# Two packed table transfers, GpSimd on the rest of weight piece 1, and the first step's products ordered by operand parts

## The chip, the cores and the metric

The kernel runs on 8 cores of one Trainium2 chip. Each core computes 4 of the 32 sequences and exchanges nothing with the others. The metric is device time in microseconds (us) of the slowest core. Times inside a run are counted from the first instruction of the core that is shown.

## The reference

One layer of a perceiver: cross attention, a selective scan, and self attention with a mixture of experts, each added to its input. The change lies in the cross attention's first step and in how tables are loaded; what is computed there is this:

```python
q = (x @ wq).reshape(B, L, NUM_HEADS, HEAD_DIM)
k = (x @ wk).reshape(B, L, NUM_KV_HEADS, HEAD_DIM)
v = (x @ wv).reshape(B, L, NUM_KV_HEADS, HEAD_DIM)
q = rms_norm(q, q_norm_w)
k = rms_norm(k, k_norm_w)
k_ctx = (h_ctx_kv @ wk_ctx).reshape(B, T, NUM_KV_HEADS, HEAD_DIM)
v_ctx = (h_ctx_kv @ wv_ctx).reshape(B, T, NUM_KV_HEADS, HEAD_DIM)
k_ctx = rms_norm(k_ctx, k_norm_w)
q = q * cos + rotate_half(q) * sin
k = k * cos + rotate_half(k) * sin
```

Here `x` is the normalised input. Scores, softmax, values and the output projection follow, then the scan, the self attention and the experts.

## The kernel before

**Layout.** A core has 256 tokens in two tiles of 128 rows. Weights come as pieces of 128 x 1024 floats (512 KB) into a ring of 12 slots. Every piece is split in two before use: `round` (ScalarE, line 110) writes its leading part to `w_high`, and `rest` (line 115) writes what is left to `w_low`. A product is then three matmuls (line 126): high x high, high x low, low x high. The set `POOL_RESTS` names the pieces whose `rest` GpSimd makes; VectorE makes the others. Activations are split in the same way: `x_split` fills `XT` and `context_split` fills `CT`, the high part by ScalarE and the low part by VectorE.

**Cross attention.** It has 8 steps, one for each of 4 head groups and 2 token tiles. Step 0 uses piece 0 (query weights) and piece 1 (key, value and context weights), step 1 uses pieces 2 and 3. Products of the steps go to the two PSUM banks `J0` and `J1` in turn, in the order q(0) in `J1`, ctx(0) in `J0`, kv(0) in `J1`, q(1) in `J0`, ctx(1) in `J1`, kv(1) in `J0`. A bank is refilled when ScalarE and VectorE have read it. Of q, VectorE writes the rope products `t1` and `t2` (lines 526 to 529), then ScalarE takes the squares (line 398). Then GpSimd adds the two products (line 686), makes the root (lines 675 and 677) and scales (line 681). Of ctx, ScalarE takes squares and copies the values (line 413), then VectorE multiplies the keys (line 541). Of kv, ScalarE squares first, then VectorE does the rope. TensorE transposes q and k (lines 760 and 767), ScalarE and VectorE copy them out (lines 423 and 556), and TensorE makes the scores (line 780). VectorE takes the maxima, ScalarE the exponentials (line 431) and the normalised probabilities (line 437), TensorE transposes these (line 789), and so on.

**Order.** Every engine runs a list written by hand and waits on semaphores. So an instruction that waits holds all that stands behind it on its engine. SyncE issues the transfers in this order: the first tile of `x`, piece 0, the first half of the context, piece 1, the tables `cos`, `sin`, `qnorm` and `knorm` (64 KB each, the last two spread to 128 partitions by the transfer), pieces 2 and 3, the second tile of `x`, the second half of the context, pieces 4 to 11, then eight small tables of the later stages (`load_tables`), and then further pieces as ring slots come free. VectorE waits for all four tables at one semaphore and then makes `cosw` and `sinw` from them (lines 629 to 631), which the rope of q(0) needs. GpSimd also makes the roots of the layer norm of the second token tile (`deviation(1)`, lines 663 and 665), behind all of `norms(0)`; VectorE's `normalise_tokens(1)` (line 513) waits for it and stands ahead of `k_copy(0)` (line 556), for which the first scores wait.

## Time and profile before

| | us |
|---|---|
| median of 3 runs (lowest, highest) | 314.17 (313.26, 315.67) |
| the profiled execution, its time | 314.69 |
| its span on the slowest core, core 2 | 312.9 |
| spans of its 8 cores | 308.1 to 312.9 |

| engine | busy us (share of the span) |
|---|---|
| PE, matmuls | 265.2 (85%) |
| DVE | 193.7 (62%) |
| ACT | 175.3 (56%) |
| POOL | 166.5 (53%) |

The profile shows one execution on its slowest core. PE is TensorE, DVE VectorE, ACT ScalarE, POOL GpSimd and SP SyncE. In a row of the timeline the first number is the start, the second the length, and the bracket tells how long the engine sat idle before and what ended that.

### The profile page before, as it was taken

The numbers are of one execution on the slowest core, as the hardware profiler recorded it, in microseconds if no ns is written. First come the engines' busy times: TensorE is split into PE (matmuls) and PEld (weight loads), VectorE is DVE, ScalarE is ACT, GpSimd is POOL, SyncE is SP. The second block draws the span as 40 slices with busy tenths as digits, with TensorE's granted clock in tenths as the row PEclk, the third lists the DMA queues.
The fourth block names the chain that finished last, engine by engine and source line by source line (L and its number), as shares of the span: only waits on it lengthen the run. The fifth ranks groups of instructions, "written<-read, shape, count | busy, mean of one in ns | idle before, by whom it ended". The sixth has DMA issues, their size and how long they took to land. (4 is left out here: it accounts for less than half of the span.)

```text
span 312.9 us, 5574 instructions; the slowest of 8 cores (308.1 to 312.9 us)
## 1 busy us (share of the span) xinstructions
PE 265.2 (85%) x1922; PEld 243.1 (78%) x1922; DVE 193.7 (62%) x429; ACT 175.3 (56%) x542; POOL 166.5 (53%) x186
## 2 busy tenths in 40 slices
PE   4639797989999696776876899999998699999995
PEld 4429686878888585564655799999998699999994
DVE  2567767767767537997996444444445345767672
ACT  2363967867867675855520255555555256666631
POOL 3077676977876531456553057777665205443432
PEclk9756999999999899695557999999999999999999
...
GB/s 155 269 319 256 81 168 69 108 154 62 68 134 104 32 69 69 1 2 0 0 0 2 0 69 2 137 117 103 101 101 103 153 0 161 194 160 145 2 0 36
DMA packets 11708, 28.98 MB, mean 93 GB/s; under 512 B 2368, under 2 KB 4672, under 8 KB 11456
## 3 DMA queue, kind: packets, MB, share of 16 engines
...
q14 instruction: 12, 0.10, 0.1%
q10 hardware_dynamic: 144, 0.07, 0.1%
...
## 5 line engine op out<-in xcount | busy, mean ns | idle before, releaser
L110 ACT ACTIVATE w_high<-w_raw 128x1024 fp32r<-128x1024 f32 (+1 forms) x53 | 50.2, 951 | 6.3 <-DMA w_raw<-w_attn_dram 6.3
L115 POOL TENSOR_TENSOR w_low<-w_raw,w_high 128x1024 fp32r<-128x1024 f32 (+1 forms) x22 | 49.1, 2232 | 7.6 <-ACT w_high L110 6.7
L115 DVE TENSOR_TENSOR w_low<-w_raw,w_high 128x768 fp32r<-128x768 f32 (+1 forms) x31 | 38.8, 1255 | 7.4 <-ACT w_high L110 7.4
L1546 POOL TENSOR_TENSOR me_HH<-me_hw,me_HH 128x256 fp32r<-128x256 f32 x25 | 22.2, 886 | 37.8 <-ACT me_HH L1448 37.7
L126 PE MATMUL xa_J<-w_high,xa_XT 128*128 128x512 f32 (+1 forms) x64 | 21.7, 390 | 7.6 <-DVE w_low L115 2.9
L126 PE MATMUL sa_J<-sa_HT,w_high 128*128 128x256 f32 x128 | 24.9, 292 | 0.9 <-DVE sa_HT L1241 0.9
L1285 POOL TENSOR_TENSOR sa_PR<-sa_PR,sa_rinv 128x256 f32<-128x256 f32 x16 | 9.8, 615 | 27.6 <-DVE sa_rinv L1218 27.6
L947 ACT ACTIVATE ss_decay<-si_dt,A 128x126 f32<-128x126 f32 x64 | 19.6, 391 | 7.5 <-POOL si_dt L263 4.7
L1069 PE MATMUL ss_Y<-ident,ss_cs 128*128 128x128 f32 x64 | 17.2, 425 | 7.2 <-POOL ss_cs L1036 7.2
L1036 POOL TENSOR_TENSOR ss_cs<-ss_cy 128x256 f32<-128x256 f32 x14 | 14.4, 1030 | 16.2 <-DVE ss_cy L983 16.2
L996 DVE TENSOR_TENSOR_SCAN ss_state<-ss_decay,ss_bx 128x512 f32<-128x512 f32 x16 | 21.7, 1354 | 2.1 <-POOL ss_bx L1025 2.1
L126 PE MATMUL me_ACC<-w_high,me_HH 128*128 128x256 f32 x100 | 22.4, 287 | 0.2
L1069 PEld LDWEIGHTS ss_Y<-ident,ss_cs 128*128 128x128 f32 x64 | 13.5, 300 | 10.1 <-POOL ss_cs L1036 10.0
L1448 ACT ACTIVATE me_HH<-me_hw 128x256 fp32r<-128x256 f32 x25 | 10.5, 419 | 18.7 <-DVE me_hw L1513 18.3
L126 PEld LDWEIGHTS sa_J<-sa_HT,w_high 128*128 128x128 f32 x128 | 19.8, 191 | 1.1 <-DVE sa_HT L1241 1.1
L126 PEld LDWEIGHTS xa_J<-w_high,xa_XT 128*128 128x128 f32 x64 | 12.5, 205 | 9.9 <-DVE xa_XT L518 3.2
L1175 ACT ACTIVATE sa_PR<-sa_S,sa_nmax 128x128 f32<-128x128 f32 x32 | 11.5, 365 | 14.1 <-DVE sa_nmax L1213 14.1
L126 PE MATMUL me_G<-me_HT,w_high 128*128 128x256 f32 x100 | 19.0, 284 | 0.4 <-issue 0.4
L398 ACT ACTIVATE xa_sq<-xa_J 128x128 f32<-128x128 f32 x56 | 14.8, 294 | 7.6 <-DVE xa_t L529 5.1
L126 PE MATMUL me_U<-me_HT,w_high 128*128 128x256 f32 x100 | 18.9, 282 | 0.0
L1513 DVE TENSOR_TENSOR me_hw<-me_C,me_hu 128x256 f32<-128x256 f32 x22 | 9.3, 425 | 15.1 <-PE me_C L1575 15.0
L126 PE MATMUL sa_J<-sa_HT,w_low 128*128 128x256 f32 x64 | 18.2, 284 | 0.0
...
## 6 DMA issues: line engine op xcount, KB each, us to landing
w_raw<-w_attn_dram SPq DMA_DIRECT2D x28, 512.0 KB, 4.5
...
```

The lines of the kernel that those rows point to most:

```text
L110: act.activation(self.part(HI, j), self.raw(j), ACT.Copy).then_inc(self.rounded, 1)
L115: engine.tensor_tensor(self.part(LO, j), self.raw(j), self.part(HI, j), ALU.subtract).then_inc(self.ready(j)[0], 1)
L126: last = pe.matmul(out, lhs(a), rhs(b), start=start and (a, b) == THREE[0], stop=stop and (a, b) == THREE[-1], **kw)
L398: return act.activation(sq[:, head, :], src, ACT.Square, scale=HD ** -0.5, accum_out=ss[s % 2][:, head, :])
L947: last = act.activation(decay[q % DECAY_RING][:, m, :, 1:], inputs[t].dt[:, half, :].rearrange("p (b l) -> p b l", l=LEN)[:, :, 1:], ACT.E ...
L996: dve.tensor_tensor_scan(state[q % RING][:].rearrange("p m t -> p (m t)"), decay[q % DECAY_RING][:].rearrange("p m b l -> p (m b l)"), bx[ ...
L1036: pool.tensor_tensor(cs[q % RING][:], cy[q % RING][:, 0:2, :], cy[q % RING][:, 2:4, :], ALU.add).then_inc(cs_full, 1)
L1069: mm = pe.matmul(Y[:, t, half, :], cs[q % RING][:, m, :], ident[:], start=False, stop=q % PER_HALF == PER_HALF - 1 and m == 1, skip_group_ ...
L1175: last = act.activation(PR[h % 2][:, t, :], S[h % 2][:, t * P:(t + 1) * P], ACT.Exp, bias=nmax[h % 2][:, t:t + 1], accum_out=rsum[h % 2][: ...
L1285: pool.tensor_tensor(PR[h % 2][:], PR[h % 2][:], rinv[h % 2][:, :, None].broadcast_to([P, NT, P]), ALU.mult).then_inc(pr_full, 1)
L1448: act.activation(HH[i % 2][:, HI], hw[i % 2][:], ACT.Copy).then_inc(hh_hi, 1)
L1546: pool.tensor_tensor(HH[i % 2][:, LO], hw[i % 2][:], HH[i % 2][:, HI], ALU.subtract).then_inc(hh_full, 1)
```

## The change

Three things are edited. **Transfers:** the four tables become one tensor `rope_norm` of 128 x 512 floats (256 KB, 2 KB a partition, the norm weights repeated over the partitions on the host). It is loaded into `tab` by one transfer, which stands ahead of piece 1 instead of behind it. The eight tables of the later stages become one tensor `plain` (128 x 648 floats) and one transfer at the place where the eight stood; views of it replace the eight tiles. **Rests and rounds:** piece 1 joins `POOL_RESTS`, so its `rest` moves from VectorE to GpSimd, ahead of `norms(0)`. On ScalarE `round` of piece 2 moves up from behind kv(0) to a place ahead of the squares of q(0). On VectorE `rest` of piece 2 moves up from behind kv(0) to a place right behind the rope of q(0). **First products:** for step 0 TensorE makes q and ctx part by part. For q: high x high once the high parts are there, then high x low, then low x high. For ctx: high x high, then low x high, and last high x low, which alone needs the `rest` of piece 1. Matmuls are as many and as large as before.

```diff
-POOL_RESTS = {j for _, by_pool in XA_SPLITS for j in by_pool} | set(SA_SPLITS.values())
+POOL_RESTS = {1} | {j for _, by_pool in XA_SPLITS for j in by_pool} | set(SA_SPLITS.values())
...
             sp.dma_start(ctx_raw[:, :, CT_TILE[0]], d["ctxT"][:, :, CT_TILE[0]]).then_inc(ctx_in[0], 16)
+            sp.dma_start(tab[:], d["rope_norm"]).then_inc(tab_in, 16)
             w.load(sp, 1)
-            for dst, src in ((cos, d["cos"]), (sin, d["sin"]), (normw[0], d["qnorm"].partition_broadcast(P)),
-                             (normw[1], d["knorm"].partition_broadcast(P))):
-                sp.dma_start(dst[:, :], src).then_inc(tab_in, 16)
...
             w.round(act, 1)
+            w.round(act, 2)
             project_q(0)
             project_context(0)
             project_kv(0)
-            w.round(act, 2)
             w.round(act, 3)
...
             context_split(0)
-            w.rest(dve, 1)
-            dve.wait_ge(tab_in, 4 * 16)
+            dve.wait_ge(tab_in, 16)
...
             project_q(0)
+            w.rest(dve, 2)
             project_context(0)
             project_kv(0)
-            w.rest(dve, 2)
             moments(1)
...
             first.constants(pool)
+            w.rest(pool, 1)
             norms(0)
...
+            def first_query():
+                x_bank, n = j_use["x", 0]
+                bank = refill(pe, j_use["q", 0], J_act, J_dve)
+                for (a, b), part in zip(THREE, ((J_act[x_bank], n + 1), w.ready(piece["q", 0]), (J_dve[x_bank], n + 1))):
+                    pe.wait_ge(*part)
+                    if b == HI:
+                        pe.wait_ge(w.rounded, piece["q", 0] + 1)
+                    for c in range(KD):
+                        mm = pe.matmul(J[bank][:, :], XT[:, a, c, 0:P], wq(b, 0, c), start=(a, b) == (HI, HI) and c == 0,
+                                       stop=(a, b) == (LO, HI) and c == KD - 1)
+                mm.then_inc(J_full[bank], 1)
+            def first_context():
+                bank = refill(pe, j_use["ctx", 0], J_act, J_dve)
+                for (a, b), part in (((HI, HI), (ct_hi, 1)), ((LO, HI), (ct_full, 1)), ((HI, LO), w.ready(piece["kv", 0]))):
...
-            x_parts(0)
-            project_q(0)
-            project_context(0)
+            first_query()
+            first_context()
             project_kv(0)
...
-    for name, src in (("w_x", d["xproj"].rearrange("(k p) n -> p k n", p=P)), ("w_dt", d["dtproj"]), ("dt_bias", d["dtbias"]),
-                      ("alog", d["alog"].rearrange("(k p) n -> p k n", p=P)), ("skip", d["skip"]),
-                      ("ln1", d["ln1"]), ("ln2", d["ln2"]),
-                      ("wr", d["wr"].rearrange("(k p) n -> p k n", p=P))):
-        sp.dma_start(tables[name][:], src).then_inc(tables["plain_in"], 16)
+    sp.dma_start(tables["plain"][:], d["plain"]).then_inc(tables["plain_in"], 16)
```

The order of instructions, first on ScalarE from the split of the first context half to the round of piece 3, with the semaphores each waits for (`w_landed1` is the landing of piece 1; `xa_J1` holds q(0), then kv(0), and `xa_J0` ctx(0)). Before:

```order
L442 ACTIVATE xa_CT<-xa_ctx_raw 128x2x256 [waits xa_ctx_in0]
L110 ACTIVATE w_high<-w_raw 128x1024 [waits w_landed1]
L398 ACTIVATE xa_sq,xa_ss0<-xa_J1 128x128 [waits xa_J_dve1]
L398 ACTIVATE xa_sq,xa_ss0<-xa_J1 128x128 x3
L398 ACTIVATE xa_sq,xa_ss0<-xa_J0 128x128 [waits xa_J_full0]
L398 ACTIVATE xa_sq,xa_ss0<-xa_J0 128x128
L413 ACTIVATE xa_VC0<-xa_J0 128x256
L398 ACTIVATE xa_sq,xa_ss0<-xa_J1 128x128 [waits xa_J_full1]
L110 ACTIVATE w_high<-w_raw 128x1024 [waits w_landed2]
L110 ACTIVATE w_high<-w_raw 128x1024 [waits w_landed3]
```

Now:

```order
L441 ACTIVATE xa_CT<-xa_ctx_raw 128x2x256 [waits xa_ctx_in0]
L110 ACTIVATE w_high<-w_raw 128x1024 [waits w_landed1]
L110 ACTIVATE w_high<-w_raw 128x1024 [waits w_landed2]
L397 ACTIVATE xa_sq,xa_ss0<-xa_J1 128x128 [waits xa_J_dve1]
L397 ACTIVATE xa_sq,xa_ss0<-xa_J1 128x128 x3
L397 ACTIVATE xa_sq,xa_ss0<-xa_J0 128x128 [waits xa_J_full0]
L397 ACTIVATE xa_sq,xa_ss0<-xa_J0 128x128
L412 ACTIVATE xa_VC0<-xa_J0 128x256
L397 ACTIVATE xa_sq,xa_ss0<-xa_J1 128x128 [waits xa_J_full1]
L110 ACTIVATE w_high<-w_raw 128x1024 [waits w_landed3]
```

The round of piece 2, with its wait for the landing, now stands ahead of all squares of step 0.

On VectorE, from the low part of the first context half (the rests are line 115, the tables lines 629 to 631 before and 627 to 629 now). Before:

```order
L502 TENSOR_TENSOR xa_CT<-xa_ctx_raw,xa_CT 128x2x256 [waits xa_ct_hi]
L115 TENSOR_TENSOR w_low<-w_raw,w_high 128x1024 [waits w_rounded]
L629 SCALAR_TENSOR_TENSOR xa_cosw0<-xa_cos,xa_normw0 128x128 [waits xa_tab_in]
...
L526 TENSOR_TENSOR xa_t10<-xa_J1,xa_cosw0 128x512 [waits xa_J_full1,xa_tabs]
L527 TENSOR_TENSOR xa_t20<-xa_J1,xa_sinw0 128x4x64
L529 TENSOR_TENSOR xa_t20<-xa_J1,xa_sinw0 128x4x64
L541 TENSOR_TENSOR xa_t10<-xa_J0,xa_normw1 128x256 [waits xa_J_act0]
```

Now:

```order
L501 TENSOR_TENSOR xa_CT<-xa_ctx_raw,xa_CT 128x2x256 [waits xa_ct_hi]
L627 SCALAR_TENSOR_TENSOR xa_cosw0<-xa_tab 128x128 [waits xa_tab_in]
...
L525 TENSOR_TENSOR xa_t10<-xa_J1,xa_cosw0 128x512 [waits xa_J_full1,xa_tabs]
L526 TENSOR_TENSOR xa_t20<-xa_J1,xa_sinw0 128x4x64
L528 TENSOR_TENSOR xa_t20<-xa_J1,xa_sinw0 128x4x64
L115 TENSOR_TENSOR w_low<-w_raw,w_high 128x1024 [waits w_rounded]
L540 TENSOR_TENSOR xa_t10<-xa_J0,xa_tab 128x256 [waits xa_J_act0]
```

The rest of piece 1 is gone from here, and the rest of piece 2 stands between the rope of q(0) and the keys of ctx(0).

On GpSimd, from the constants of the scan to the scaling of q(0), as it is now:

```order
L183 MEMSET si0_mhalf 128x1
L115 TENSOR_TENSOR w_low<-w_raw,w_high 128x1024 [waits w_rounded]
L684 TENSOR_TENSOR xa_t10<-xa_t10,xa_t20 128x512 [waits xa_J_dve1]
L673 TENSOR_TENSOR xa_var<-xa_ss0,xa_eps 128x4 [waits xa_J_act1]
L675 TENSOR_TENSOR xa_rs<-xa_var,xa_mhalf 128x4 [waits xa_var_full]
L679 TENSOR_TENSOR xa_qn0<-xa_t10,xa_rs 128x512 [waits xa_t_sum,xa_rs_full]
```

Before, the add of the rope products (line 686 there, 684 here) followed the memset directly; the rest of piece 1 now stands ahead of it.

## Rows read from the trace of the kernel before

**Rows 1.** Spans and mean granted clock of cores, slowest and fastest:

```profile
core 2: 312.9 us, clock 0.911
core 3: 308.1 us, clock 0.937
```

**Rows 2.** Timeline, PE, first transpose of probabilities on core 2, then core 3:

```profile
34.71 0.66 PE L789 MATMUL xa_T<-ident,xa_PR 128*128 128x128 f32 x4 [0.19 <-ACT xa_PR L437]
31.63 0.66 PE L789 MATMUL xa_T<-ident,xa_PR 128*128 128x128 f32 x4 [0.18 <-ACT xa_PR L437]
```

**Rows 3.** Timeline, PE of core 2: ctx(0), kv(0), q(1), first scores:

```profile
13.18 0.55 PE L126 MATMUL xa_J<-w_high,xa_CT 128*128 128x256 f32 x1 [1.05 <-DVE w_low L115]
...
17.97 0.58 PE L126 MATMUL xa_J<-w_high,xa_XT 128*128 128x256 f32 x1 [1.89 <-ACT xa_sq L398]
...
22.52 0.77 PE L126 MATMUL xa_J<-w_high,xa_XT 128*128 128x512 f32 x1 [2.90 <-DVE w_low L115]
...
29.78 0.56 PE L780 MATMUL xa_S<-xa_KT,xa_QT 128*128 128x192 f32 x2
```

**Rows 4.** Timeline, ACT of core 2: round of piece 1, first square of q(0):

```profile
10.60 1.06 ACT L110 ACTIVATE w_high<-w_raw 128x1024 fp32r<-128x1024 f32 x1 [1.23 <-DMA w_raw<-w_attn_dram]
16.77 0.28 ACT L398 ACTIVATE xa_sq<-xa_J 128x128 f32<-128x128 f32 x1 [5.10 <-DVE xa_t L529]
```

**Rows 5.** Timeline, DVE of core 2: tables, rope of q(0), rest of piece 2, normalise_tokens(1), k_copy(0):

```profile
14.31 0.29 DVE L629 SCALAR_TENSOR_TENSOR xa_cosw<-xa_cos,xa_normw 128x128 f32<-128x128 f32 x1 [1.39 <-DMA xa_normw<-knorm_dram]
...
16.32 0.42 DVE L529 TENSOR_TENSOR xa_t<-xa_J,xa_sinw 128x256 f32<-128x256 f32 x1
...
21.14 1.24 DVE L115 TENSOR_TENSOR w_low<-w_raw,w_high 128x1024 fp32r<-128x1024 f32 x1
...
27.32 1.37 DVE L513 TENSOR_SCALAR xa_xn<-X,xa_mv,xa_rstd 128x256 f32<-128x256 f32 x1
29.12 0.56 DVE L556 COPY xa_KT<-xa_T 128x384 f32<-128x384 f32 x1 [0.43 <-PE xa_T L769]
```

**Rows 6.** DMA issues, last number us to landing: piece 1, table knorm, piece 2:

```profile
w_raw<-w_attn_dram SPq DMA_DIRECT2D x1, 512.0 KB, 8.2
xa_normw<-knorm_dram SPq DMA_DIRECT2D x1, 64.0 KB, 9.2
w_raw<-w_attn_dram SPq DMA_DIRECT2D x1, 512.0 KB, 10.2
```

**Rows 7.** Timeline, SP of core 2: issues of pieces 1 to 3, last small table, next piece:

```profile
2.34 0.59 SPq L106 DMA_DIRECT2D w_raw<-w_attn_dram  x1
...
5.77 1.26 SPq L106 DMA_DIRECT2D w_raw<-w_attn_dram  x2
...
28.92 0.43 SPq L865 DMA_DIRECT2D wr<-wr_dram  x1
34.55 0.33 SPq L106 DMA_DIRECT2D w_raw<-w_attn_dram  x1
```

**Rows 8.** Timeline, POOL of core 2: norms(0) from its first add, end of deviation(1):

```profile
16.82 1.26 POOL L686 TENSOR_TENSOR xa_t<-xa_t 128x512 f32<-128x512 f32 x1 [10.23 <-DVE xa_t L529]
...
21.38 1.71 POOL L677 TENSOR_TENSOR xa_rs<-xa_var,xa_mhalf 128x3 f32<-128x3 f32 x1
...
24.95 0.56 POOL L665 TENSOR_TENSOR xa_rstd<-xa_rstd,xa_mhalf 128x1 f32<-128x1 f32 x1
```

**Rows 9.** A stage of core 2: busy us by engine, then granted clock, DMA share, GB/s:

```profile
10.00:12.00 2.00, 1.77 (x6) 1.05 (x6) 1.07 (x3) 1.06 (x1) 0.00 (x0) 0.87 1.08 251
```

**Rows 10.** Timeline, core 2: a rest on GpSimd; a GpSimd add and a VectorE rest together:

```profile
44.80 2.40 POOL L115 TENSOR_TENSOR w_low<-w_raw,w_high 128x1024 fp32r<-128x1024 f32 x1
...
36.00 1.28 POOL L686 TENSOR_TENSOR xa_t<-xa_t 128x512 f32<-128x512 f32 x1 [2.07 <-DVE xa_t L529]
...
36.33 2.04 DVE L115 TENSOR_TENSOR w_low<-w_raw,w_high 128x1024 fp32r<-128x1024 f32 x1 [0.42 <-ACT w_high L110]
```

**Rows 11.** The page: granted TensorE clock of core 2 in 40 equal slices, tenths:

```profile
PEclk9756999999999899695557999999999999999999
```

More of the change, by code:

```diff
@@ L294, in cross_attention @@
         ident, ident_r, mask_r = tables["ident"], tables["ident_r"], tables["xmask_r"]
-        cosw, sinw, normw = ([sb(f"{n}{j}", [P, HD]) for j in range(2)] for n in ("cosw", "sinw", "normw"))
-        cos, sin = sb("cos", [P, HD]), sb("sin", [P, HD])
+        cosw, sinw = ([sb(f"{n}{j}", [P, HD]) for j in range(2)] for n in ("cosw", "sinw"))
+        tab = sb("tab", [P, 4, HD])
+        cos, sin, normw = tab[:, 0, :], tab[:, 1, :], [tab[:, 2, :], tab[:, 3, :]]
         mhalf, eps, lneps, scrap = sb("mhalf", [P, 7]), sb("eps", [P, 7]), sb("lneps", [P, 1]), sb("scrap", [P, NT])
@@ L753, in project_kv @@
                     mm = product(pe, J[bank][:, 0:256], lambda a: XT[:, a, c, t * P:(t + 1) * P], lambda a: wkv(a, g, c, 0), c == 0, c == KD - 1)
+                mm.then_inc(J_full[bank], 1)
[9 more added lines that the diff above has]
+                                       stop=(a, b) == (LO, HI) and c == KD - 1)
+                mm.then_inc(J_full[bank], 1)
+            def first_context():
+                bank = refill(pe, j_use["ctx", 0], J_act, J_dve)
+                for (a, b), part in (((HI, HI), (ct_hi, 1)), ((LO, HI), (ct_full, 1)), ((HI, LO), w.ready(piece["kv", 0]))):
+                    pe.wait_ge(*part)
+                    if b == HI:
+                        pe.wait_ge(w.rounded, piece["kv", 0] + 1)
+                    for batch in range(2):
+                        for c in range(KD):
+                            mm = pe.matmul(J[bank][:, batch * 256:(batch + 1) * 256], CT[:, a, c, batch * CTX:(batch + 1) * CTX], wkv(b, 0, c, 1),
+                                           start=(a, b, batch, c) == (HI, HI, 0, 0), stop=(a, b) == (HI, LO) and c == KD - 1, skip_group_check=True)
                 mm.then_inc(J_full[bank], 1)
@@ L859, in load_tables, with plain_views @@
 def load_tables(sp, tables, d):
[L861 to L868 removed]
+    sp.dma_start(tables["plain"][:], d["plain"]).then_inc(tables["plain_in"], 16)
+PLAIN_TABLES = 1
+PLAIN_WIDTHS = {"w_x": KD * (DTRANK + 2 * DSTATE), "w_dt": DIM, "dt_bias": KD, "alog": KD * DSTATE, "skip": KD, "ln1": KD, "ln2": KD, "wr": KD * EXPERTS}
+def plain_views(plain):
+    views, at = {}, 0
+    for name, width in PLAIN_WIDTHS.items():
+        view = plain[:, at:at + width]
+        views[name] = view.rearrange("p (k n) -> p k n", k=KD) if name in ("w_x", "alog", "wr") else view
+        at += width
+    return views
 CONVERTED_TABLES = (("sel_bc", "sel_bc"), ("smask_r", "smask"), ("sel_e", "sel_e"))
@@ L1627, in constants @@
     return {
-        "ident": np.eye(P, dtype=np.float32), "cos": cos, "sin": sin,
+        "ident": np.eye(P, dtype=np.float32),
         "sel_bc": np.repeat((np.arange(BC_PARTS * 2 * DSTATE)[:, None] % (2 * DSTATE) == np.arange(2 * DSTATE)[None, :]).astype(np.float32)[:, :, None], P, axis=2),
@@ L1669, in layouts @@
         "w_attn": np.stack(pieces), "w_moe": np.concatenate([gate, up, down], axis=2)[UNIT_ORDER],
-        "wr": a["L0_ffn_gate_w"].T, "xproj": a["L0_attn_x_proj_w"].T, "dtproj": a["L0_attn_dt_proj_w"].T,
-        "dtbias": a["L0_attn_dt_proj_b"].reshape(KD, P).T, "alog": a["L0_attn_A_log"], "skip": a["L0_attn_D"].reshape(KD, P).T,
-        "ln1": a["L0_ffn_ln1_w"].reshape(KD, P).T, "ln2": a["L0_ffn_ln2_w"].reshape(KD, P).T, "qnorm": a["L0_xattn_q_norm_w"], "knorm": a["L0_xattn_k_norm_w"],
+        "plain": np.concatenate([
+            halves(a["L0_attn_x_proj_w"].T).reshape(P, -1), a["L0_attn_dt_proj_w"].T, a["L0_attn_dt_proj_b"].reshape(KD, P).T,
+            halves(a["L0_attn_A_log"]).reshape(P, -1), a["L0_attn_D"].reshape(KD, P).T, a["L0_ffn_ln1_w"].reshape(KD, P).T,
+            a["L0_ffn_ln2_w"].reshape(KD, P).T, halves(a["L0_ffn_gate_w"].T).reshape(P, -1)], axis=1),
+        "rope_norm": np.concatenate([*rope_tables()] + [np.tile(a[n], (P, 1)) for n in ("L0_xattn_q_norm_w", "L0_xattn_k_norm_w")], axis=1),
     }
@@ L1694, in perceiver_layer @@
         }
+        tables.update(plain_views(tables["plain"]))
         with ExitStack() as for_scan:
```

8 lines of the change are left out of this document (2 added, 6 removed).

## The prediction

> **What bounds the kernel now.** I read the spans of the cores first, then the first 35 us of the slowest core engine by engine, then where the transfers land. The change touches nothing behind step 0 of the cross attention except one table transfer, so the first question is whether a microsecond won at the start reaches the end. Two cores answer it. Core 2 begins its first transposes of probabilities at 34.71 and has a span of 312.9; core 3 begins them at 31.63 and has 308.1 [rows 1, 2]. From that point on they need 278.2 and 276.5, so most of the 4.8 us between them is there at 34.71 already (3.1 us), and what is won at the start is kept. TensorE is 85% busy over the whole span, but in the start it waits three times, and that share does not tell it: 1.05 us before ctx(0), 1.89 before kv(0), 2.90 before q(1) [rows 3].
>
> Each wait has a cause further up. ctx(0) waits for VectorE's rest of piece 1. kv(0) waits for ScalarE's squares of q(0), which began at 16.77 after 5.10 us of idling for the rope [rows 4]; the rope waited for the tables, whose making began at 14.31 when `knorm` had landed [rows 5]. That 64 KB table was issued behind piece 1 and took 9.2 us to land, longer than the 8.2 us of the 512 KB piece ahead of it [rows 6]. q(1) waits for VectorE's rest of piece 2, which stands behind kv(0) in VectorE's list and so ran only at 21.14 [rows 5], though piece 2, issued at 5.77, had landed 10.2 us later, at 16.0 [rows 6, 7]. From q(1) at 22.52 to the scores at 29.78 TensorE works through 7.26 us.
>
> A second chain lies close behind: GpSimd's norms(0) run from 16.82, and deviation(1) ends at 24.95 + 0.56 = 25.51 [rows 8]. VectorE's normalise_tokens(1) needs it, but began only at 27.32, because the rope of the late q(1) stood ahead; k_copy(0) ends at 29.12 + 0.56 = 29.68, and the scores follow 0.10 later [rows 3, 5].
>
> **The change, part by part.** All on core 2, the slowest.
>
> *Piece 1 and the tables.* Piece 1 lands at 2.34 + 8.2 = 10.5 now [rows 6, 7]. 256 KB of tables go ahead of it; at the 251 GB/s of that stretch [rows 9] they are 1.04 us. Before, part of the tables was already under way beside piece 1, so the delay lies between 0 and 1.04; I take half, 0.5, and piece 1 at 11.0. The tables stand ahead of it, so I put them at 11.0 at the latest, against 14.31. From the first table operation to the end of the rope VectorE needed 16.74 - 14.31 = 2.43 [rows 5]. The product q(0) was done at 13.18 - 1.05 = 12.1 at the latest before, and making it by parts only lets it begin earlier. The rope then ends by 13.4, 3.3 us earlier than 16.74.
>
> *Rest of piece 1 on GpSimd.* Round of piece 1: 11.0 + 1.06 = 12.1 [rows 4]. A rest took GpSimd 2.40, against 1.24 on VectorE [rows 5, 10]: it ends at 14.5. Before, ctx(0) began at 13.18 and ended at 17.97 - 1.89 = 16.1, so its 12 matmuls took 2.9. Now eight of them need no rest and begin at 12.1; the last four follow the rest and end at 15.5. Nothing waits for this: the next step is later.
>
> *Round of piece 2 ahead of the squares.* This adds a wait for a landing on ScalarE, and behind it are queued the squares of q(0), then ctx's copies, for which GpSimd, kv(0) and VectorE wait. Piece 2 is now issued right behind piece 1. It cannot land before its 524 KB have passed, 2.09 us at 251 GB/s, so at 13.1; and I bound it above by its landing before, 16.0. I take 14.0, nearer the lower end, because four table transfers, one of them 9.2 us long, no longer stand between the pieces. Round until 15.1, squares from 15.1 against 16.77: 1.7 us won. They take 1.2 (16.77 to the release at 17.97), so kv(0) begins at 16.3 and, 1.65 long as before (17.97 to 22.52 less 2.90), ends at 17.9.
>
> *Rest of piece 2 behind the rope.* Its round ends at 15.1; GpSimd's add (14.5 to 15.8) may hold it, so 15.8 to 17.0. It is off the path then, and q(1) begins behind kv(0) at 17.9, 4.6 us earlier. Through 7.26 us as before, TensorE would be at the scores at 25.2.
>
> *GpSimd.* Its add begins at 14.5 instead of 16.82; its root then waits for the squares, which are 1.7 earlier. So deviation(1) ends 1.7 earlier, at 23.8. Normalise_tokens(1) now waits for that and no longer for the rope of q(1) (4.80 behind q(1)'s begin: 22.7). With 1.37 and 0.56 as before, k_copy ends at 25.7 and the scores begin at 25.8. GpSimd's chain is the later of the two by 0.6: what was TensorE's stall becomes VectorE's wait for GpSimd. The gain is 29.78 - 25.8 = 4.0 us.
>
> *How the two engines get in each other's way.* A VectorE rest that met a GpSimd add at 36.00 took 2.04 instead of 1.24, and GpSimd's root of three columns took 1.71 at 21.38, while VectorE's rest of piece 2 ran [rows 5, 8, 10]. The chain of 8.69 us (16.82 to 25.51) already holds such a stretch, so I add none. The Trainium skill ("SBUF — State Buffer", section "SBUF: two separate sides") states a stricter rule: a GpSimd operation, and a VectorE operation with two SBUF inputs, take one port pair as an exclusive lock for the whole instruction. The rows agree, with waits of 0.8. It speaks against a 2.40 us instruction put beside VectorE's work; by it the six table operations would have to be over at 12.1, and the rival below is what happens if they are not.
>
> *The eight small tables as one transfer.* SyncE was done issuing them at 29.35 and its next transfer left at 34.55 [rows 7], so 5.2 us of waiting hide the issues; at no cover each would cost its 0.4. No gain, no loss.
>
> **Sum.** The profiled execution took 314.69, of which 312.9 are its span. 314.69 - 4.0 = 310.7; the median of the runs is 0.5 lower, so I predict 310.2. Ends of the estimate: piece 1 at 10.5 and piece 2 at 13.1 let GpSimd add at 14.0 and squares begin at 14.2, so the chain is 2.8 earlier, the scores begin at 24.7 and 5.1 us are won, 309.1. Piece 2 at 16.0 as before: squares at 17.1, deviation(1) at 25.8, scores at 27.8, 1.9 won, 312.3.
>
> **Rivals.**
> - *ScalarE waits for piece 2.* It lands as late as before, since what makes it late isn't the tables: 312.3, as just worked out. For it: piece 1 took 8.2 us and piece 2 10.2, with the transfers near full share (1.08) in the stretch [rows 6, 9]. Against it: its issue moves up past four transfers.
> - *The port.* The packed table lands after 12.1, so GpSimd holds the port until 14.5; then tables and rope end at 14.5 + 2.43 = 16.9, and GpSimd's add begins there instead of at 16.82. Chain plus 0.1, scores at 27.6, 2.2 won: 312.0. Against it: the table stands ahead of piece 1, and its round takes a further 1.06.
> - *The clock.* The granted clock fell to its lower level (1.2 GHz) after the early waits: over the third of the 40 slices of the span, 15.6 to 23.5, it is 0.5, in the fourth 0.6, and from the fifth, at 31.3, it is back near the upper level (2.4 GHz), after TensorE had worked without a wait from 22.52 [rows 3, 11]. If the new wait for GpSimd keeps it low until the first transposes, then of the 4.93 us between 29.78 and 34.71 at most half is TensorE's and doubles: 2.5 lost of 4.0, 312.7.
> - *Nothing reaches the end.* A later wait, for a piece or a table, takes it all: 314.2. Against it: cores 2 and 3.
> - *Slower than before.* Each microsecond by which the squares are late is one for GpSimd's chain. With the squares at s the scores begin at 25.51 + (s - 16.77) + 1.37 + 0.56 + 0.10; that is 29.78 at s = 19.0. So once piece 2 lands after 19.0 - 1.1 = 17.9, 1.9 us later than before, the kernel is slower, and 3 us beyond that it is at 317.2. Only a transfer that falls behind though it is issued earlier would do that.
>
> **How the numbers follow.** About 1%, 3.1 us, is what a measurement of this kernel can tell from no change; faster by that is below 311.0. My forecast, 310.2, has 0.64, and its own range is 309.1 to 311.2. ScalarE's wait has 0.13, the port 0.06, the clock 0.06, no effect 0.06, slower 0.05, of which 0.04 is by over 1%. Faster by over 1% is nearly all of the first, 0.62; slower 0.04; the rest, 0.34, within 1%. The range reaches from 308.3 (the lower end less 0.8 for the spread of runs) to 313.0, which takes in the port, the clock and ScalarE's wait; left out are no effect, slower, and about 0.07 below.
>
> **What would show it.** In the profile after: tables made before 12.1 on VectorE, no wait for `knorm`; squares of q(0) near 15.1, and if ScalarE idles before them for a piece, how long; no wait of TensorE for piece 2 ahead of q(1), which begins near 18; VectorE waiting for GpSimd's root ahead of normalise_tokens(1); the first transposes near 30.7, and 276 to 278 us behind them. I am wrong if the transposes come at 30.7 but the rest has grown, or if ScalarE's wait for piece 2 lasts past 16.

## The result and the profile after

| | before | after |
|---|---|---|
| median of 10 runs each, us | 314.42 | 312.35 |
| profiled execution, its time | 314.69 | 312.29 |
| its slowest core, span | core 2, 312.9 | core 2, 310.1 |
| spans of its 8 cores | 308.1 to 312.9 | 306.9 to 310.1 |

The ratio of the two kernels' times is 0.9924, with a 95% interval of 0.9904 to 0.9943. The medians differ by 2.1 us, where 4.0 was forecast. 312.35 lies inside the wide range of 308.3 to 313.0, but neither in the forecast's own range of 309.1 to 311.2 nor in the likeliest class, faster by over 1%: 0.76% is within 1%. One of the ten executions after (326.51 us), in which the cores of one die ran at a lower clock, is left out of the ratio, as are others like it from all ratios, from the medians under "Experiments" and from the spreads at the end.

The first step of core 2 went almost as foreseen. TensorE of core 2 after, from the timeline (start, length, idle time before and what ended it):

```profile
12.62 1.40 PE L777 MATMUL xa_J<-w_high,xa_CT 128*128 128x256 f32 x8 [2.02 <-ACT w_high L110]
14.98 1.22 PE L777 MATMUL xa_J<-w_low,xa_CT 128*128 128x256 f32 x4 [0.96 <-POOL w_low L115]
...
17.70 0.76 PE L126 MATMUL xa_J<-w_high,xa_XT 128*128 128x512 f32 x1 [0.22 <-issue]
...
26.12 0.56 PE L805 MATMUL xa_S<-xa_KT,xa_QT 128*128 128x192 f32 x2 [1.49 <-issue]
...
31.04 0.65 PE L814 MATMUL xa_T<-ident,xa_PR 128*128 128x128 f32 x4 [0.17 <-ACT xa_PR L436]
```

Against [rows 2, 3]: q(1) begins at 17.70 instead of 22.52 and waits for no piece; the scores begin at 26.12 instead of 29.78, the transposes of probabilities at 31.04 instead of 34.71. ScalarE of core 2 after: the rounds of pieces 1 and 2, and the first square:

```profile
11.42 1.06 ACT L110 ACTIVATE w_high<-w_raw 128x1024 fp32r<-128x1024 f32 x1 [1.89 <-DMA w_raw<-w_attn_dram]
13.45 1.06 ACT L110 ACTIVATE w_high<-w_raw 128x1024 fp32r<-128x1024 f32 x1 [0.97 <-DMA w_raw<-w_attn_dram]
14.41 0.26 ACT L397 ACTIVATE xa_sq<-xa_J 128x128 f32<-128x128 f32 x1
```

VectorE of core 2 after: first table operation, rest of piece 2, normalise_tokens(1), k_copy(0):

```profile
10.16 0.28 DVE L627 SCALAR_TENSOR_TENSOR xa_cosw<-xa_tab 128x128 f32<-128x128 f32 x1
...
14.54 1.48 DVE L115 TENSOR_TENSOR w_low<-w_raw,w_high 128x1024 fp32r<-128x1024 f32 x1 [1.96 <-ACT w_high L110]
...
24.20 1.35 DVE L512 TENSOR_SCALAR xa_xn<-X,xa_mv,xa_rstd 128x256 f32<-128x256 f32 x1 [0.72 <-POOL xa_rstd L663]
25.47 0.55 DVE L555 COPY xa_KT<-xa_T 128x384 f32<-128x384 f32 x1
```

GpSimd of core 2 after: rest of piece 1, add, start of the root, end of deviation(1):

```profile
12.56 2.37 POOL L115 TENSOR_TENSOR w_low<-w_raw,w_high 128x1024 fp32r<-128x1024 f32 x1 [6.05 <-ACT w_high L110]
14.90 2.25 POOL L684 TENSOR_TENSOR xa_t<-xa_t 128x512 f32<-128x512 f32 x1
17.11 0.20 POOL L673 TENSOR_TENSOR xa_var<-xa_ss,xa_eps 128x4 f32<-128x4 f32 x1
...
23.61 0.56 POOL L663 TENSOR_TENSOR xa_rstd<-xa_rstd,xa_mhalf 128x1 f32<-128x1 f32 x1
```

The wait for `knorm` is gone ([rows 5] had the tables at 14.31). What stands in front of the scores is now GpSimd's chain, for which VectorE waits 0.72 us. SyncE issued the one table transfer at 12.83 and its next piece only at 30.90, so the eight issues that are gone were indeed covered:

```profile
12.83 0.98 SPq L885 DMA_DIRECT2D plain<-plain_dram  x1
30.90 0.33 SPq L106 DMA_DIRECT2D w_raw<-w_attn_dram  x1
```

**Where the rest of the gain went.** The time is that of the slowest core, so the two parts of every core's span belong side by side: the start of its first transposes, and what it still needs from there ("behind" is span less that start; each number is from the timeline of that core's TensorE and its span).

| core | scores begin, before / after | first transposes, before / after | behind, before / after | span, before / after |
|---|---|---|---|---|
| 0 | 28.85 / 26.06 | 33.77 / 30.98 | 278.3 / 276.3 | 312.1 / 307.3 |
| 1 | 28.47 / 25.14 | 33.39 / 31.70 | 276.9 / 277.5 | 310.3 / 309.2 |
| 2 | 29.78 / 26.12 | 34.71 / 31.04 | 278.2 / 279.1 | 312.9 / 310.1 |
| 3 | 26.71 / 27.00 | 31.63 / 31.92 | 276.5 / 277.9 | 308.1 / 309.8 |
| 4 | 27.06 / 25.05 | 31.98 / 32.78 | 278.4 / 276.1 | 310.4 / 308.9 |
| 5 | 29.60 / 26.12 | 34.52 / 31.04 | 278.1 / 278.9 | 312.6 / 309.9 |
| 6 | 29.04 / 25.64 | 33.97 / 30.57 | 276.5 / 277.6 | 310.5 / 308.2 |
| 7 | 26.55 / 24.44 | 31.48 / 29.36 | 278.3 / 277.5 | 309.8 / 306.9 |

Three things can be read from it. The first transposes come 2.0 us earlier on the mean (33.18 to 31.17), not 3.7 as on core 2. Cores 1 and 4 need 6.56 and 7.73 us after the change from scores to transposes, where the others need 4.92 or 4.93. And "behind" is no constant: after the change it lies between 276.1 and 279.1, on the same code.

The second and third go with TensorE's clock. Core 4 after, in windows (window, its length, busy us of PE, PEld, DVE, ACT and POOL, granted clock, DMA share, GB/s; PEld is TensorE's loading of weights):

```profile
20.00:25.00 5.00, 2.83 (x21) 2.42 (x21) 3.50 (x7) 2.30 (x15) 4.68 (x8) 0.99 1.00 326
25.00:30.00 5.00, 4.07 (x14) 3.70 (x14) 2.77 (x9) 0.84 (x4) 4.49 (x7) 0.50 0.52 191
30.00:35.00 5.00, 4.94 (x17) 4.26 (x18) 2.31 (x7) 4.59 (x17) 0.53 (x1) 0.50 0.90 159
```

Between its scores and its transposes it ran at the lower level (0.50, that is 1.2 GHz), after TensorE had been busy for 2.83 of the 5 us ahead. Cores 1 and 4 are the two that were at 1.00 from 15 to 20 us; the other six stood between 0.50 and 0.67 there, ahead of their scores.

The stretch that moves "behind" lies near 105 us. Before, cores 0, 2, 4, 5 and 7 have a granted clock below 1.00 between 100 and 110 us, and need 278.1 to 278.4; cores 1, 3 and 6 stay at 1.00 and need 276.5 to 276.9. After, cores 0 and 4 stay at 1.00 and need 276.1 to 276.3; the other six do not and need 277.5 to 279.1. Cores 0 and 2 after are a matched pair: they begin the same transposes of step 6 within 0.04 us, and the scores of step 7 2.58 us apart. Timeline of TensorE on core 0, then on core 2:

```profile
100.73 1.34 PE L814 MATMUL xa_T<-ident,xa_PR 128*128 128x128 f32 x8 [1.52 <-ACT xa_PR L436]
...
105.76 0.49 PE L805 MATMUL xa_S<-xa_KT,xa_QT 128*128 128x192 f32 x2
...
100.77 1.34 PE L814 MATMUL xa_T<-ident,xa_PR 128*128 128x128 f32 x8 [1.50 <-ACT xa_PR L436]
...
108.34 0.80 PE L805 MATMUL xa_S<-xa_KT,xa_QT 128*128 128x192 f32 x2
```

The windows of core 0, then of core 2:

```profile
100.00:105.00 5.00, 3.37 (x22) 2.61 (x23) 3.36 (x9) 3.40 (x7) 2.70 (x3) 1.00 0.00 0
105.00:110.00 5.00, 5.00 (x37) 4.61 (x35) 2.39 (x6) 4.04 (x13) 2.14 (x1) 1.00 0.00 0
...
100.00:105.00 5.00, 3.33 (x15) 2.71 (x16) 3.24 (x8) 3.43 (x8) 2.73 (x3) 0.71 0.00 0
105.00:110.00 5.00, 5.00 (x21) 4.35 (x21) 1.34 (x3) 1.42 (x3) 0.00 (x0) 0.60 0.00 0
```

Waits of 1.5 and 0.87 us, with the transposes between them, came before on both; core 0 kept the upper level (1.00), core 2 did not, and 2.58 of the 2.8 us between their spans arise there. Why the one kept it and the other did not is open. The page's clock row shows the same in its fourteenth slice of 40 (100.8 to 108.5 us): 5 here, 8 before [rows 11].

```profile
PEclk9869999999999599695665999999999999999999
```

Core 2 of the kernel before lost clock here as well, for a shorter stretch; its window:

```profile
105.00:110.00 5.00, 4.10 (x19) 3.39 (x19) 2.47 (x4) 2.05 (x4) 1.35 (x3) 0.70 0.00 0
```

### The profile page after: what moved, and what is told of

It is laid out like the page before. It is cut to its first block and busy times, and to the rows that moved or that the text cites. A ratio compares the mean times of both kernels' runs of the same rounds, so it can differ in the third digit from the quotient of the medians.

```text
span 310.1 us, 5566 instructions; the slowest of 8 cores (306.9 to 310.1 us)
## 1 busy us (share of the span) xinstructions
PE 264.6 (85%) x1922; PEld 242.4 (78%) x1922; DVE 193.6 (62%) x428; ACT 175.0 (56%) x542; POOL 169.2 (55%) x187
## 3 DMA queue, kind: packets, MB, share of 16 engines
q0 software_dynamic: 688, 2.39, 3.1%
## 5 line engine op out<-in xcount | busy, mean ns | idle before, releaser
L115 POOL TENSOR_TENSOR w_low<-w_raw,w_high 128x1024 fp32r<-128x1024 f32 (+1 forms) x23 | 51.4, 2236 | 14.7 <-ACT w_high L110 13.7
L1101 PE MATMUL ss_Y<-ident,ss_cs 128*128 128x128 f32 x64 | 16.2, 405 | 8.8 <-POOL ss_cs L1068 8.8
L1101 PEld LDWEIGHTS ss_Y<-ident,ss_cs 128*128 128x128 f32 x64 | 12.7, 282 | 11.5 <-POOL ss_cs L1068 11.3
L126 PE MATMUL xa_J<-w_high,xa_XT 128*128 128x256 f32 (+1 forms) x60 | 19.8, 382 | 1.3 <-DVE xa_XT L517 0.9
L1207 ACT ACTIVATE sa_PR<-sa_S,sa_nmax 128x128 f32<-128x128 f32 x32 | 11.5, 363 | 14.2 <-DVE sa_nmax L1245 14.2
L126 PE MATMUL sa_J<-sa_HT,w_low 128*128 128x256 f32 x64 | 17.9, 280 | 0.0
L1245 DVE TENSOR_REDUCE sa_nmax<-sa_S 128x2 f32<-128x256 f32 x16 | 6.8, 425 | 17.6 <-PE sa_S L1349 17.6
L126 PEld LDWEIGHTS me_ACC<-w_high,me_HH 128*128 128x128 f32 x100 | 17.0, 188 | 0.9 <-POOL me_HH L1578 0.5
```

Source lines behind the costliest of these rows:

```text
L115: engine.tensor_tensor(self.part(LO, j), self.raw(j), self.part(HI, j), ALU.subtract).then_inc(self.ready(j)[0], 1)
L126: last = pe.matmul(out, lhs(a), rhs(b), start=start and (a, b) == THREE[0], stop=stop and (a, b) == THREE[-1], **kw)
L1101: mm = pe.matmul(Y[:, t, half, :], cs[q % RING][:, m, :], ident[:], start=False, stop=q % PER_HALF == PER_HALF - 1 and m == 1, skip_group_ ...
L1207: last = act.activation(PR[h % 2][:, t, :], S[h % 2][:, t * P:(t + 1) * P], ACT.Exp, bias=nmax[h % 2][:, t:t + 1], accum_out=rsum[h % 2][: ...
```

## Experiments

Theory: the edits win what was worked out on core 2's start, and two clock losses on single cores, ahead of the first transposes and near 105 us, decide how much of it the slowest core keeps. Rivals: GpSimd's collisions with VectorE eat the gain; single parts of the change are worth nothing or cost time; the stretch near 105 costs nothing, since the cores wait there anyway. Every ratio is to the kernel before on the same chip. e1 to e4, e5 to e8 and e9 to e11 ran together, and the changed kernel apart from them; between these groups the ratios compare, not the medians. "Start" is the mean begin of the scores over the cores, "behind" as above; both are of the profiled execution.

| run | median us | ratio (95%) | start | slowest first transposes | behind |
|---|---|---|---|---|---|
| changed kernel | 312.34 | 0.9924 (0.9904 to 0.9943) | 25.70 | 32.78 | 276.1 to 279.1 |
| e1_rest1_vector | 311.19 | 0.9863 (0.9823 to 0.9903) | 24.64 | 32.03 | 275.6 to 278.8 |
| e2_tables_only | 314.09 | 0.9975 (0.9958 to 0.9991) | 27.70 | 33.74 | 276.9 to 279.8 |
| e3_piece2_only | 313.66 | 0.9960 (0.9938 to 0.9982) | 27.13 | 35.32 | 276.3 to 279.6 |
| e4_warm | 311.04 | 0.9855 (0.9817 to 0.9894) | 26.07 | 31.50 | 276.7 to 278.3 |
| e5_rest1_vector_warm | 310.05 | 0.9854 (0.9824 to 0.9884) | 25.06 | 30.81 | 276.2 to 278.2 |
| e6_warm_both | 309.25 | 0.9825 (0.9796 to 0.9853) | 24.62 | 29.77 | 276.7 to 277.6 |
| e7_table_behind | 313.29 | 0.9962 (0.9930 to 0.9994) | 26.51 | 32.01 | 276.3 to 278.0 |
| e8_by_operand | 311.40 | 0.9898 (0.9859 to 0.9938) | 25.73 | 31.36 | 276.0 to 278.9 |
| e9_before_tail | 313.38 | 0.9957 (0.9934 to 0.9980) | 28.05 | 33.76 | 276.5 to 277.0 |
| e10_after_warm_both | 309.97 | 0.9847 (0.9808 to 0.9886) | 26.21 | 32.30 | 275.9 to 276.7 |
| e11_best | 308.84 | 0.9815 (0.9781 to 0.9849) | 25.02 | 30.43 | 276.3 to 276.7 |

### The parts of the change

**e1_rest1_vector.** The changed kernel, rest of piece 1 on VectorE behind the rope of q(0), not on GpSimd:

```diff
-POOL_RESTS = {1} | {j for ...
+POOL_RESTS = {j for ...
             project_q(0)
+            w.rest(dve, 1)
             w.rest(dve, 2)
...
-            w.rest(pool, 1)
```

> The changed kernel, but the rest of piece 1 goes back to VectorE, to the idle stretch behind the rope of q(0) (there VectorE waited 1.96 us for the round of piece 2). Theory: GpSimd's chain now sets the first scores, and the rest of piece 1, 2.37 us on GpSimd and then a collision with VectorE's rest of piece 2 (its add took 2.25 instead of 1.26), is on it. Without it the add begins at about 12.6 instead of 14.9, deviation(1) ends near 22.3 instead of 24.2, the scores begin 1.2 to 1.8 us earlier than in the changed kernel, and the time falls by 1 to 1.5, to about 311. Rival: the end is set elsewhere (a clock that falls later, or piece 2's landing), and the time stays within 0.4 us of the changed kernel's 312.35.

The start is 1.06 us earlier on the mean than in the changed kernel, a little less than the 1.2 to 1.8 expected, and the ratio is 0.9863 against 0.9924. GpSimd of core 2 in this run:

```profile
12.81 2.18 POOL L685 TENSOR_TENSOR xa_t<-xa_t 128x512 f32<-128x512 f32 x1 [5.91 <-DVE xa_t L528]
16.41 0.21 POOL L674 TENSOR_TENSOR xa_var<-xa_ss,xa_eps 128x4 f32<-128x4 f32 x1 [1.42 <-ACT xa_sq L397]
```

The add still takes 2.18, since VectorE's rest of piece 1 lies beside it, but it is over 1.42 us before the squares are there. So the move of this rest to GpSimd, into the chain for which the scores wait, costs time; e10 and e11 below, which ran together, agree. The clock loss ahead of the transposes struck cores 2 and 5 here (6.58 and 7.13 us from scores to transposes).

**e2_tables_only.** The kernel before, with `rope_norm` packed and ahead of piece 1, nothing else:

```diff
+            sp.dma_start(tab[:], d["rope_norm"]).then_inc(tab_in, 16)
             w.load(sp, 1)
-            for dst, src in ((cos, d["cos"]), (sin, d["sin"]), ...
-                sp.dma_start(dst[:, :], src).then_inc(tab_in, 16)
```

> The kernel before with one part of the change: cos, sin and the norm weights as one transfer ahead of piece 1, nothing else. Theory: this removes VectorE's wait for knorm, which only some cores had (1.39 us on the slowest core), and puts piece 1 back by 0.5 to 1; the rest of piece 2 still stands behind kv(0). So cores that had the wait gain 0.5 to 1, the others lose up to 0.9, and the slowest core gains about 0.7: 313.7. Rival: the small tables slowed the pieces behind them too, then the scores begin 2 us earlier and the time falls by 2.

**e3_piece2_only.** The kernel before, with `round` and `rest` of piece 2 at their new places, nothing else:

```diff
             w.round(act, 1)
+            w.round(act, 2)
             project_q(0)
...
             project_kv(0)
-            w.round(act, 2)
...
             project_q(0)
+            w.rest(dve, 2)
             project_context(0)
             project_kv(0)
-            w.rest(dve, 2)
```

> The kernel before with one part of the change: the round of piece 2 ahead of the squares of q(0) and its rest behind the rope of q(0). Theory: TensorE's wait of 2.9 us ahead of q(1) goes, but GpSimd's chain begins as late as before (the rope still waits for knorm), so normalise_tokens(1) can move only from 27.3 to about 25.5 and the scores gain at most 1.8 us: about 313, and no more than 1.5 us of gain. Rival: TensorE's wait was the only limit, then the scores gain 2.9 and the time falls below 312.

Alone, they bring 0.25% and 0.4%, near what their theories expected, and a start 0.6 and 1.1 us earlier (28.26 before), 1.7 in sum; the change has 2.6. Each leaves the other's wait in place: on core 2 of e2, q(1) still waits 2.90 us for the rest of piece 2, and on core 2 of e3 the tables, and with them the rope, still wait 1.74 us for `knorm`. The third transfer edit, the packing of the eight later tables, was not run alone. The run with piece 2 alone also shows the clock loss: cores 0 and 2 needed 6.59 and 7.16 us from scores to transposes, so its slowest first transposes, 35.32, are later than before although its scores are earlier.

**e7_table_behind.** The changed kernel with `rope_norm` issued behind piece 1:

```diff
-            sp.dma_start(tab[:], d["rope_norm"]).then_inc(tab_in, 16)
             w.load(sp, 1)
+            sp.dma_start(tab[:], d["rope_norm"]).then_inc(tab_in, 16)
```

> The changed kernel with the packed table rope_norm issued behind piece 1 instead of ahead of it. Theory (GpSimd's rest of piece 1 and VectorE's operations with two SBUF inputs hold each other up): piece 1 lands up to 0.8 us earlier than 11.4 on core 2, the table 1 us or more later than 9.5; GpSimd's rest is then under way when the tables are made, the tables are stretched or late, the rope of q(0) ends at 14.5 to 16.6 instead of 12.57, the scores begin 1 to 2 us later (27 to 28 on core 2), and the time is 313.0 to 314.0. Rival (piece 1 is what counts, the tables have slack since the squares wait for piece 2 until 14.41): the rope ends by 14.4 and the scores begin at the same time or up to 0.8 earlier; 311.3 to 312.4.

The ratio is 0.9962 against 0.9924, and the start 0.8 us later on the mean (0.27 on core 2, where 1 to 2 were expected): about half of the gain is gone, though the two intervals overlap. GpSimd and VectorE of core 2 in this run:

```profile
11.25 2.38 POOL L115 TENSOR_TENSOR w_low<-w_raw,w_high 128x1024 fp32r<-128x1024 f32 x1 [4.72 <-ACT w_high L110]
15.31 2.20 POOL L684 TENSOR_TENSOR xa_t<-xa_t 128x512 f32<-128x512 f32 x1 [1.69 <-DVE xa_t L528]
```

```profile
11.12 0.28 DVE L627 SCALAR_TENSOR_TENSOR xa_cosw<-xa_tab 128x128 f32<-128x128 f32 x1
11.32 2.39 DVE L628 SCALAR_TENSOR_TENSOR xa_sinw<-xa_tab 128x64 f32<-128x64 f32 x1
13.63 0.21 DVE L629 SCALAR_TENSOR_TENSOR xa_sinw<-xa_tab 128x64 f32<-128x64 f32 x1
```

A table operation that takes 0.22 on core 2 of the changed kernel took 2.39 and ended at 13.71, when GpSimd's rest had ended at 13.63. That is the prediction's port rival, made to happen. The Trainium skill ("SBUF — State Buffer", section "SBUF: two separate sides") says that whichever of the two starts first keeps the shared port pair for its whole instruction; these rows agree, and in the changed kernel GpSimd's add of 2.25, which began behind VectorE's rest of piece 2, does too. On cores 5 to 7 of the changed kernel the add began first: it took 1.26 to 1.27, and the rest 2.19 to 2.30.

**e8_by_operand.** The changed kernel with the old code for the first products:

```diff
-            first_query()
-            first_context()
+            x_parts(0)
+            project_q(0)
+            project_context(0)
```

> The changed kernel with the products of the first step as they were before, q(0) behind the whole split of x, and each k chunk of q(0) and ctx(0) with its three parts in turn, so that the whole of ctx(0) waits for GpSimd's rest of piece 1. Theory (the order by parts is what pays for the slow rest on GpSimd): ctx(0) begins near 14.9 instead of 12.6 on core 2, kv(0) near 17.8 instead of 16.0, the scores 1.3 to 1.8 us later than 26.1, time 313.0 to 314.2. Rival (GpSimd's add and the squares behind piece 2 set the pace, and ctx(0) has slack): kv(0) within 0.7 of 16.0 and the time within 0.5 of 312.3.

Neither held as a whole: kv(0) is as late as the theory has it (17.56), but the scores are not, and the time lies under both. TensorE of core 2 in this run:

```profile
14.86 0.55 PE L126 MATMUL xa_J<-w_high,xa_CT 128*128 128x256 f32 x1 [5.05 <-POOL w_low L115]
...
19.25 0.47 PE L126 MATMUL xa_J<-w_high,xa_XT 128*128 128x512 f32 x1 [0.69 <-ACT xa_VC L412]
...
25.73 0.56 PE L805 MATMUL xa_S<-xa_KT,xa_QT 128*128 128x192 f32 x2 [0.25 <-issue]
```

ctx(0) is 2.24 us later and q(1) 1.55, and yet the scores are not: 25.73 on core 2, and 25.73 on the mean against 25.70 in the changed kernel. The rounds of piece 1 began at 10.99 here and 11.04 there on the mean, so the landings don't explain it. GpSimd works on q(0) meanwhile, and on core 2 its small step for ctx(0) and kv(0) fell clear of VectorE's rest of piece 3 (0.20, where the changed kernel has 1.18); deviation(1) ended at 23.36 where the changed kernel has 24.17. VectorE began normalise_tokens(1) only at 23.80, behind its own work, and on no core of this run did it wait for GpSimd there. So one limit takes the place of the other, and the products by parts are worth nothing at the scores. The ratio, 0.9898, does not speak for them either.

### The clock

**e4_warm.** The changed kernel with idle matmuls of the identity (into a bank that nothing reads yet) in TensorE's waits of the first step:

```diff
             first_query()
+            keep_warm(pe, S[0].rearrange("p a n -> p (a n)"), ident, 7)
             first_context()
...
+                    if b == LO:
+                        keep_warm(pe, S[0].rearrange("p a n -> p (a n)"), ident, 4)
...
             project_kv(1)
+            keep_warm(pe, S[0].rearrange("p a n -> p (a n)"), ident, 6)
             scores(0)
```

> The changed kernel with 17 more matmuls of the identity on TensorE, put into its waits of the start (7 ahead of ctx(0), 4 ahead of its last part, 6 ahead of the first scores); no result uses them. Theory: in the changed kernel some cores lost 1.6 to 2.8 us between the scores and the first transposes, because the granted clock was at its lower level there; with TensorE busy it stays up, those cores come to 4.9 us for this stretch like the others, and the time falls by 0.3 to 1 us. Rival: what is gained at the start is given back by the clock later on, at 100 to 110 us; then the time stays within 0.3 us.

Every core now needs 4.92 or 4.93 us from its scores to its transposes, though the scores are not earlier (26.07 on the mean); the ratio is 0.9855 against 0.9924. That is more than the 0.3 to 1 us expected: 1.3 by the medians, 2.2 by the ratios. Core 4 here, in the windows where it stood at 0.50 in the changed kernel:

```profile
25.00:30.00 5.00, 3.98 (x26) 3.42 (x25) 3.78 (x12) 1.91 (x10) 4.69 (x9) 1.00 0.78 294
30.00:35.00 5.00, 4.49 (x31) 3.57 (x29) 4.09 (x6) 5.00 (x21) 2.77 (x5) 1.00 0.78 118
```

**e5_rest1_vector_warm.** e1 and such matmuls (7, 2 and 4) together.

> The changed kernel with the rest of piece 1 back on VectorE behind the rope of q(0), and with idle matmuls of the identity in TensorE's three waits of the first step (7 ahead of ctx(0), 2 ahead of its last part, 4 ahead of scores(0)). Theory (what is won at GpSimd and what is lost by TensorE's lower clock ahead of the first transposes are two separate costs): scores begin near 24.6 on the mean over the cores, as with the rest on VectorE alone, every core needs 4.9 us from there to its first transposes (29.6), and the time is 309.6 to 310.4, about 1 us below each edit alone (311.2 and 311.0). Rival (both edits remove the same loss): 311.0 or more, ratio no better than 0.986.

Inconclusive: the median is 1 us lower than with each edit alone, but that is another group, and the ratios are the same (0.9854, 0.9863, 0.9855). Cores 0, 4 and 5, three of the four slowest, have the stretch at the lower level near 105 us and 278.0 to 278.2 behind their transposes. e10 and e11 below settle it.

**e6_warm_both.** e5, and idle matmuls in step 6:

```diff
+                if s == XA_STEPS - 2:
+                    pe.wait_ge(exp_full[0], 2 * (s + 1))
+                    keep_warm(pe, S[0].rearrange("p a n -> p (a n)"), ident, 9)
                 p_turn(s, 0)
...
                 p_turn(s, 1)
+                if s == XA_STEPS - 2:
+                    keep_warm(pe, S[0].rearrange("p a n -> p (a n)"), ident, 7)
```

> The kernel of the run before it in this call, and in step 6 of the cross attention 9 idle matmuls of the identity ahead of the transposes of probabilities and 7 behind them, where TensorE waits 1.50 us and 0.87 us near 100 us of the span. Theory (the slowest cores are those whose granted clock is at half level for a stretch near 100 to 109 us, which costs 1.5 to 2.8 us of the time behind the first transposes): no core shows the lower level there, every core needs 276 to 276.7 us behind its first transposes, and the time is 307.5 to 308.8, 1.5 us or more below the run without these matmuls. Rival 1 (the clock falls there whatever TensorE does): no gain over that run, 309.6 to 310.4. Rival 2 (the lower level only comes later, at the next waits): the stretch near 100 is at the upper level, another one behind it is not, and the time is the same within 0.5.

No core is at the lower level near 105 any more, and "behind" shrinks to 276.7 to 277.6. But the gain over e5 is 0.8 us and not 1.5. The 7 matmuls were too long: they are 14 instructions, and took 1.73 us in a wait of 0.87.

```profile
100.78 1.73 PE L134 MATMUL xa_S<-ident 128*128 128x128 f32 x14
```

**e9_before_tail and e10_after_warm_both.** The kernel before with 9 and 3 such matmuls in step 6 alone; and the changed kernel with those of e4 and the same 9 and 3.

> The kernel before, with nothing of the change, and with idle matmuls of the identity in step 6 of the cross attention alone: 9 ahead of the transposes of probabilities and 3 behind them. Theory (a slowest core is slow twice, by its late first transposes, 34.71 us, and by a stretch at half clock near 105 us, which makes 278.2 us behind them of 276.5): no core is at half level near 105, the slowest core's span is 34.7 + 276.6 = 311.3, and the time is 312.8 to 313.4, about 1.3 us below before. Rival (the stretch costs the slowest core nothing, since it waits there anyway): the time of before, within 0.4.

> The changed kernel (rest of piece 1 on GpSimd, as changed), with idle matmuls in TensorE's waits of the first step (7, 4 and 6) and in step 6 of the cross attention (9 and 3). Theory (with the clock taken out at both places, what is left between this run and the kernel before with its own step 6 kept busy is the change itself, on the slowest core's start: 34.7 against at most 31.9): first transposes at 31.0 on the mean, 276.6 behind them, spans at most 308.5, time 309.7 to 310.4, so 2.5 to 3.3 us below that run. Rival (the change is worth no more than the 2.1 us it showed): 311 or more.

The times held, to 0.1 us, in both. Core 2 of e9, in the two windows around the stretch (0.70 in the second before):

```profile
100.00:105.00 5.00, 4.98 (x44) 4.78 (x43) 2.58 (x10) 4.21 (x14) 4.77 (x7) 1.00 0.27 102
105.00:110.00 5.00, 5.00 (x36) 4.54 (x34) 3.46 (x6) 2.44 (x5) 0.30 (x1) 1.00 0.00 0
```

This edit alone takes 1.5 us off the kernel before (313.38 against 314.88 in its group), so the stretch at half clock was on the slowest core's path, and the rival that it costs nothing falls. From e9 to e10 the median falls by 313.38 - 309.97 = 3.4 us, where the change itself showed 2.1 and 4.0 were forecast. In both profiled executions every core is at 1.00 between 100 and 110 us and needs 4.92 or 4.93 from scores to transposes. But the 3.4 is not the change alone. e10 also has the idle matmuls of the first step: all its cores are at 1.00 from 10 to 35 us, while those of e9 stand between 0.50 and 0.66 from 20 to 25. In the changed kernel these matmuls do not make the scores earlier (e4); what they would do to the kernel before was not run. And the two profiled executions, the fastest of e9 and the slowest of e10, differ by 1.9 us only.

**e11_best.** e6 with 3 instead of 7.

> The kernel with the rest of piece 1 on VectorE and idle matmuls in both places, with 3 instead of 7 behind the transposes of step 6. Theory (the 7 took 1.73 us in a wait of 0.87 and so cost the cores 0.6 us; 3 take 0.75 and fit): 276.6 us behind the first transposes instead of 277.2, time 308.6 to 308.9, 0.5 us below the run with 7. Rival (3 are too few and the clock falls on some cores again): at least one core at half level near 104 us and a time of 309.6 or more.

It held: 308.84, 6.0 us below the kernel before in its group (314.88) and the fastest version. It is 1.1 below e10, where the rest of piece 1 is on GpSimd, and its start is 1.2 earlier: that is the rest's place, with the clock out of the way (besides, e11 has 7, 2 and 4 idle matmuls in the first step and e10 7, 4 and 6). "Behind" is 276.3 to 276.7 on all cores, and the spans lie within 0.8 us; slowest and fastest core:

```profile
core 2: 306.8 us, clock 0.939
...
core 5: 306.0 us, clock 0.942
```

The Trainium skill ("TensorE: Matmul & The Clock Gate", section "HAM oscillation — how this bites in real kernels") describes a kernel whose waits between short stretches of matmuls let the clock drop again and again, so that each stretch starts cold. These runs agree in kind, with waits of 1.5 and 0.87 us, shorter than those on that page: the drops follow TensorE's waits, and with the waits filled every core stays at the upper level there (e6, e9, e10, e11).

## Why the prediction was right and wrong

*Tables and rope: right.* The tables are made from 10.16 (forecast: by 11.0), without a wait for `knorm`, and the rope is done at 12.57 (by 13.4).

*Piece 1: right, at the late side.* Its round began at 11.42 instead of 10.60; the bounds were 0 to 1.04 of delay, and 0.8 came where 0.5 was taken.

*Rest of piece 1 on GpSimd: length right, price not.* 12.56 to 14.93, 2.37 long (12.1 to 14.5). "Nothing waits for this: the next step is later" missed that GpSimd's own add stood behind it and then met VectorE's rest of piece 2: 2.25 instead of 1.26, a collision for which "I add none" was written. (On cores 5 to 7 it fell on the step behind the add, which took 1.17 to 1.18 instead of 0.20.) From add to the end of deviation(1) the chain took 24.17 - 14.90 = 9.27 where 8.69 was taken. e1 prices the move at 1.06 us on the start.

*Piece 2 and the squares: right side, better than taken.* The round began at 13.45 (14.0) and the squares at 14.41 (15.1). ScalarE idled 0.97 for the piece, so the rival that it waits as long as before did not come. The 0.7 won here did not reach the scores: the squares of q(0) were done at 15.53, but GpSimd's root stands behind its add, which ended at 17.15. The forecast's best case had a like slip: its squares at 14.2 are 2.6 us earlier, not the 2.8 put on the chain, so it comes to 309.4 and not 309.1.

*q(1), the new wait, the scores: right.* q(1) at 17.70 (17.9); VectorE waits for GpSimd's root ahead of normalise_tokens(1), 0.72; scores at 26.12 (25.8), first transposes at 31.04 (30.7).

*Products by parts: right.* They were said to let q(0) begin earlier, and to save nothing in the sum; e8 shows that they do not move the scores.

*The eight later tables: covered, as said.* The "0.4 each" was read from the last of them alone; SyncE had spent 15.64 to 29.35 on the eight.

*The step that failed: "what is won at the start is kept".* The sum took 278.2 us behind the first transposes of core 2 as a constant. It held some 1.7 us of half clock near 105 us, which core 3's 276.5 did not hold, and after the change core 2 had a longer such stretch, 279.1. The prediction had named this sign itself: "I am wrong if the transposes come at 30.7 but the rest has grown". The miss against the profiled execution, 312.29 - 310.69 = 1.60, is 0.33 at the first transposes, 0.87 behind them and 0.40 in what lies around the span (2.19 against 1.79). This last part also belongs to the change: on the mean of their executions, the kernel before, e2, e3 and e9 have 1.79 to 1.87 around the slowest span, and every run that holds the whole change or all of it but one part has 1.99 to 2.21. What causes it was not tested; of the parts only the packing of the eight later tables is in all the latter and in none of the former. The other 0.5 is that the median, 312.35, lay no lower than the profiled execution, as it had before.

*The same step, over the cores.* A gain of 4.0 us on core 2 is a gain of the slowest core only if no other core is close behind it. Cores 3, 4 and 7 made their tables at 12.0 to 12.5 before, without a wait for `knorm`, and so had less to win; core 3's round of piece 1 went from 9.87 to 12.31, and its transposes came 0.3 later than before. The slowest first transposes fell from 34.71 to 32.78, 1.9 us.

*The clock rival: the right mechanism, on other cores.* It was priced at 2.5 us lost ahead of the first transposes. Cores 1 and 4 lost 1.6 and 2.8 there, core 2 nothing. That the same thing could happen elsewhere in the span, on any core, was in no rival, though the clock row of before had it, as the 8 in its fourteenth slice [rows 11].

*That the time lies in the wide range is in part luck.* The range reached to 313.0 because of rivals at 312.0 to 312.7, and none of them happened on core 2 as written; other losses of like size filled their place.
